# Decoder block: q and k kept dimension-major in scratch, three parts written and repeated on reading

### Which function is being tuned?

```python
def reference(x, ctx_1024, mask, ...):
    x = x + attn(_layernorm(x), w_qkv, w_proj, b_proj)
    x = x + xattn(_layernorm(x), ctx_1024, ctx_1024, mask, Wq, Wk, Wv, Wo)
    x = x + ffn(_layernorm(x), w_gate, w1, w3, w2)
    return x

# attn: qkv = x @ w_qkv; q, k = rope(q), rope(k)
#       softmax(q k^T / sqrt(8)) v, heads joined, @ w_proj + b_proj
# xattn: q from x, k and v from ctx, causal and padding mask, softmax, @ Wo.T
# ffn: top-2 gates by softmax, sum of silu(x w1_e) * (x w3_e) @ w2_e
```

### What was edited?

The columns of the q and k weights are reordered on chip, so that a projected tile has its 128 partitions as (dimension, head) instead of (head, dimension); the rotary tables are loaded in the same order, and the cross weights are reordered as they are copied. Scratch holds, for each attention, q and k and part, 8 rows of 16 heads x 128 tokens (4 KB). A write carries three parts; the copies that repeated parts in SBUF are gone, and the reads place a part in each slot that needs it, three reads for q and three for k. Cross queries use the buffer of the self queries, whose rows between the parts and the maximum are set afresh by a transfer from SBUF; the expert buffers, which shared space with the self queries, have their own, and their waits for the last self scores are gone. The constants are loaded in three transfers instead of one.

```diff
+PARTS = 3
+HI, MID, LO = 0, 1, 2
+Q_SLOTS = [(0, HI, HI + 1, 3), (3, MID, LO + 1, 1), (5, MID, MID + 1, 1)]
+K_SLOTS = [(0, MID, LO + 1, 1), (2, HI, HI + 1, 3), (5, MID, MID + 1, 1)]
+STACKED = 16 * (len(Q_SLOTS) + len(K_SLOTS))
...
-        parts = sb("parts", [P, 2, 16, P], BF16)
+        parts = sb("parts", [P, 2, 2, PARTS, P], BF16)
...
-        q_room = sb("q_room", [P, NB, NH * P], BF16)
-        q_rows = q_room[0:ROWS, :, :].rearrange("p b (h t) -> p b h t", h=NH)
-        qx_rows = sb("qx_rows", [ROWS, NB, NH, P], BF16)
+        q_rows = sb("q_rows", [ROWS, NB, NH, P], BF16)
...
-        scratch = nc.dram_tensor("scratch", (NA, 2, P, SLOTS, P), BF16, kind="Internal").ap()
+        scratch = nc.dram_tensor("scratch", (NA, 2, PARTS, DH, NH * P), BF16, kind="Internal").ap()
...
-                    sp.dma_start(consts[:], const).then_inc(in_const, 16)
+                    sp.dma_start(consts[:, 0:C_COS], const[:, 0:C_COS]).then_inc(in_const, 16)
                     sp.dma_start(wqkv_sb[:], w_qkv).then_inc(in_wqkv, 16)
+                    sp.dma_start(consts[:, C_IOTA:NCONST], const[:, C_IOTA:NCONST]).then_inc(in_small, 16)
+                    sp.dma_start(trig[:], const[:, C_COS:C_IOTA].rearrange("(h d) c -> d h c", d=DH)).then_inc(in_trig, 16)
...
-            def read_rows(n, q_to):
+            def read_rows(n):
 
                 sp.wait_ge(written[n], 16)
-                for t, to in enumerate((q_to, k_rows)):
-                    sp.dma_start(to[0:QK_ROWS, n % NB, :, :],
-                                 scratch[n, t].rearrange("(h d) s t -> (d s) h t", d=DH)).then_inc(stacked[n], 16)
+                for t, (to, slots) in enumerate(((q_rows, Q_SLOTS), (k_rows, K_SLOTS))):
+                    for slot, part, end, times in slots:
+                        count = (end - part) * times
+                        src = scratch[n, t, part:end].rearrange("s d x -> (s d) x")
+                        if times > 1:
+                            src = src.unsqueeze(0).to_broadcast([times, DH, NH * P])
+                        sp.dma_start(to[DH * slot:DH * (slot + count), n % NB, :, :], src).then_inc(stacked[n], 16)
...
                 sp.wait_ge(lo_done if n < NB else lox_done, n % NB + 1)
-                sp.wait_ge(rep_done if n < NB else repx_done, n % NB + 1)
-                sp.dma_start(scratch[n].rearrange("a p s t -> p a (s t)"),
-                             tile[:, 0:2 * SLOTS, :].rearrange("p (a s) t -> p a (s t)", a=2)).then_inc(written[n], 16)
+                sp.dma_start(scratch[n].rearrange("a s d (h t) -> (d h) (a s) t", t=P),
+                             tile.rearrange("p a s t -> p (a s) t")).then_inc(written[n], 16)
...
                     sp.wait_ge(sb_ready, NU * (b + 1))
-                    read_rows(NB + b, qx_rows)
+                    sp.dma_start(q_rows[PAD_ROW:SHIFT_ROW + 2, b, :, :], fresh_rows[:]).then_inc(stacked[NB + b], 16)
+                    read_rows(NB + b)
...
-            def repeat(tile):
-
-                by8 = tile.rearrange("p (a s) t -> p a s t", a=2)
-                dve.tensor_copy(by8[:, :, 1:3, :], by8[:, :, 0:1, :].to_broadcast([P, 2, 2, P]))
-                return dve.tensor_copy(tile[:, 5:12:6, :], tile[:, 3:8:4, :])
-
-            def repeat_self(p):
-                dve.wait_ge(mid_done, p + 1)
-                repeat(parts[:, p % 2]).then_inc(rep_done, 1)
...
-            src = wqkv_sb[:, 0:2 * P].rearrange("p (h s j) -> p h s j", s=2, j=DH // 2)
-            dst = wswap[:].rearrange("p (h s j) -> p h s j", s=2, j=DH // 2)
-            dve.tensor_copy(dst[:, :, 0, :], src[:, :, 1, :])
-            dve.tensor_copy(dst[:, :, 1, :], src[:, :, 0, :]).then_inc(w_swapped, 1)
+            src = wqkv_sb[:, 0:2 * P].rearrange("p (a h d) -> p a d h", a=2, d=DH)
+            dst = wqk[:].rearrange("p a (d h) -> p a d h", d=DH)
+            dve.tensor_copy(dst[:, 0:2], src)
+            dve.tensor_copy(dst[:, 2:4, 0:DH // 2], src[:, :, DH // 2:DH])
+            dve.tensor_copy(dst[:, 2:4, DH // 2:DH], src[:, :, 0:DH // 2]).then_inc(w_swapped, 1)
...
-            pool.wait_ge(in_const, 16)
+            pool.wait_ge(in_small, 16)
             inverse_std(norm_groups[0], 1)
...
-                    if 0 <= u - QX_CLEAR < NB:
-                        clear(qx_rows, u - QX_CLEAR, qx_zero)
+                    if (n, g) == (1, 3):
+                        pool.memset(fresh_rows[:].bitcast(U32), 0).then_inc(fresh_zero, 1)
+                        pool.wait_ge(fresh_zero, 1)
+                        pool.memset(fresh_rows[0:1, :].bitcast(U32), ONES).then_inc(fresh_one, 1)
```

More of the change, by code:

```diff
@@ L75 @@
 SHIFT_ROW = 64
+FRESH = SHIFT_ROW + 2 - PAD_ROW
 BIG = 1e30
@@ L104, in decoder_block @@
         causal_f = consts[:, C_CAUSAL:C_CAUSAL + P]
-        cos_t = consts[:, C_COS:C_COS + P]
-        sin_t = consts[:, C_SIN:C_SIN + P]
+        trig = sb("trig", [P, 2 * P], F32)
+        cos_t, sin_t = trig[:, 0:P], trig[:, P:2 * P]
         iota = consts[:, C_IOTA:C_IOTA + NE]
@@ L113, in decoder_block @@
         pad_rows = sb("pad_rows", [NB, P], BF16)
+        fresh_rows = sb("fresh_rows", [FRESH, NH * P], BF16)
         wqkv_sb = sb("wqkv_sb", [P, 3 * P], F32)
-        wswap = sb("wswap", [P, 2 * P], F32)
+        wqk = sb("wqk", [P, 4, P], F32)
         wproj_sb = sb("wproj_sb", [P, P], F32)
@@ L144, in decoder_block @@
         rest = sb("rest", [P, 2, 2, P], F32)
-        parts = sb("parts", [P, 2, 16, P], BF16)
+        parts = sb("parts", [P, 2, 2, PARTS, P], BF16)
         rest_x = sb("rest_x", [P, 2, 2, P], F32)
-        parts_x = sb("parts_x", [P, 2, 16, P], BF16)
-        q_room = sb("q_room", [P, NB, NH * P], BF16)
-        q_rows = q_room[0:ROWS, :, :].rearrange("p b (h t) -> p b h t", h=NH)
-        qx_rows = sb("qx_rows", [ROWS, NB, NH, P], BF16)
+        parts_x = sb("parts_x", [P, 2, 2, PARTS, P], BF16)
+        q_rows = sb("q_rows", [ROWS, NB, NH, P], BF16)
         k_rows = sb("k_rows", [ROWS, NB, NH, P], BF16)
@@ L175, in decoder_block @@
         gates = sb("gates", [P, NB, NE], F32)
-        hid = q_room[:, 0:2, :].bitcast(F32).rearrange("p r (c t) -> p r c t", c=NC)
-        silu_sb = q_room[:, 2, :].bitcast(F32).rearrange("p (c t) -> p c t", c=NC)
-        w13_sb = q_room[:, 3:7, :].bitcast(F32).rearrange("p r x -> p (r x)").rearrange("p (e a h) -> p e a h", a=2, h=NHID)
+        hid = sb("hid", [P, 2, NC, HB * P], F32)
+        silu_sb = sb("silu_sb", [P, NC, HB * P], F32)
+        w13_sb = sb("w13_sb", [P, NE, 2, NHID], F32)
         w1_sb, w3_sb = w13_sb[:, :, 0, :], w13_sb[:, :, 1, :]
-        scratch = nc.dram_tensor("scratch", (NA, 2, P, SLOTS, P), BF16, kind="Internal").ap()
-        in_const, in_mask, in_wqkv, in_ctx = sem("in_const"), sem("in_mask"), sem("in_wqkv"), sem("in_ctx")
+        scratch = nc.dram_tensor("scratch", (NA, 2, PARTS, DH, NH * P), BF16, kind="Internal").ap()
+        in_const, in_trig, in_small, in_mask, in_wqkv, in_ctx = sem("in_const"), sem("in_trig"), sem("in_small"), sem("in_mask"), sem("in_wqkv"), sem("in_ctx")
         in_wx, in_proj, in_gate = sem("in_wx"), sem("in_proj"), sem("in_gate")
@@ L192, in decoder_block @@
         k_zero, k_ones = sem("k_zero"), sem("k_ones")
-        qx_zero, qx_ones = sem("qx_zero"), sem("qx_ones")
+        fresh_zero, fresh_one = sem("fresh_zero"), sem("fresh_one")
         v_zero, v_one = [sem("v_zero0"), sem("v_zero1")], sem("v_one")
@@ L201, in decoder_block @@
         qkv_ready, rope_done, v_ready, v_taken = sem("qkv_ready"), sem("rope_done"), sem("v_ready"), sem("v_taken")
-        sum_done, hi_done, rest_done, mid_done, lo_done, rep_done = (
-            sem("sum_done"), sem("hi_done"), sem("rest_done"), sem("mid_done"), sem("lo_done"), sem("rep_done"))
+        sum_done, hi_done, rest_done, mid_done, lo_done = (
+            sem("sum_done"), sem("hi_done"), sem("rest_done"), sem("mid_done"), sem("lo_done"))
         qkvx_ready, hix_done, vx_taken = sem("qkvx_ready"), sem("hix_done"), sem("vx_taken")
-        restx_done, midx_done, lox_done, repx_done = sem("restx_done"), sem("midx_done"), sem("lox_done"), sem("repx_done")
+        restx_done, midx_done, lox_done = sem("restx_done"), sem("midx_done"), sem("lox_done")
         written = [sem(f"written{n}") for n in range(NA)]
@@ L238, in decoder_block @@
         FIRST_SPLITS = [(NA - 2, 2), (NA - 1, 3)]
-        QX_CLEAR = 8
         GATE_STEP, GATE_ITEM = (NA - 1, 2), 4
@@ L298, in put_shift @@
                 sp.wait_ge(sa_ready, NU * (n + 1))
-                rows = q_rows if n < NB else qx_rows
-                sp.dma_start(rows[SHIFT_ROW:SHIFT_ROW + 2, n % NB, :, :], shift[:, n % 2, :])\
+                sp.dma_start(q_rows[SHIFT_ROW:SHIFT_ROW + 2, n % NB, :, :], shift[:, n % 2, :])\
                     .then_inc(shifted[n], 16)
@@ L305, in stack_self @@
                 sp.wait_ge(q_zero[p], 1)
-                read_rows(p, q_rows)
+                read_rows(p)
             for p in range(START - 2):
@@ L319, in _ @@
                     if b == 0:
```

(70 more changed lines are left out.)

### What did one profiled run look like?

One profiled execution on the slowest core, in us unless ns is written; L12 is line 12 of the kernel. 1 busy time (PEld: TensorE's weight loads), 2 busy tenths in 40 slices (PEclk: granted clock), 3 DMA queues, 4 the chain that ended last, 5 costly groups with the idle time before them and its releaser, 6 DMA issues.

```text
span 223.4 us, 5115 instructions
## 1 busy us (share of the span) xinstructions
PE 196.5 (88%) x1812; PEld 153.7 (69%) x1812; DVE 161.2 (72%) x457; ACT 104.7 (47%) x228; POOL 102.5 (46%) x155
## 2 busy tenths in 40 slices
PE   0589448979589999999999979999999999999993
PEld 0489336766367776767666646578998889888893
DVE  6788977769988787789888874676655755564554
ACT  7344533456357666656756664542325423223220
POOL 7553372658462222365756656255444334533300
PEclk9999955799799999999999995599999999999999
DMA  5727798775257657666654355000000001000001
GB/s 164 190 75 144 151 160 117 144 144 76 88 104 114 129 121 135 121 137 141 120 98 145 123 151 156 3 0 1 3 0 0 3 0 47 0 3 0 0 1 50
DMA packets 39043, 18.76 MB, mean 84 GB/s; under 512 B 26626, under 2 KB 38890, under 8 KB 39018
## 3 DMA queue, kind: packets, MB, share of 16 engines
q1 hardware_dynamic: 37658, 16.47, 36.3%
q10 hardware_dynamic: 1360, 1.97, 3.0%
HBM read 11.35 MB, written 6.82 MB: 81 GB/s over the span
## 4 chain that ended last, share of the span: by engine, by line
PE 61%; DVE 12%; issue 3%; POOL 1%; ACT 0%; DVEq 0%; ACTq 0%
PE bank_r L477 13%; PE bank_r L435 7%; PE bank_b L415 4%; PE bank_a L397 4%; PE bank_b L463 3%; PE bank_b L465 3%; PE bank_b L464 3%; PE bank_a L463 3%; PE bank_a L464 3%; PE bank_a L465 3%; PE bank_m L545 3%; PE bank_a L401 2%; PE bank_m L518 2%; DVE neg_max L782 2%; DVE xn L772 1%
## 5 line engine op out<-in xcount | busy, mean ns | idle before, releaser
L782 DVE TENSOR_REDUCE neg_max<-bank_a 128x4 f32<-128x512 f32 x64 | 43.0, 677 | 2.9 <-PE bank_a L397 2.9
L709 ACT ACTIVATE probs<-bank_b 128x512 f32<-128x512 f32 x64 | 37.7, 598 | 12.7 <-PE bank_b L415 12.3
L477 PEld LDWEIGHTS bank_r<-w_sb,q_room 128*128 128x128 f32 x256 | 30.7, 192 | 1.2
L477 PE MATMUL bank_r<-w_sb,q_room 128*128 128x128 f32 x256 | 31.1, 275 | 0.0
L435 PE MATMUL bank_r<-probs,v_aug 128*32 128x128 f32 x512 | 29.3, 304 | 0.0
L1102 POOL TENSOR_SCALAR_AFFINE_SELECT probs<-probs 128x512 f32<-128x512 f32 x32 | 20.8, 657 | 12.9 <-ACT probs L709 12.6
L657 ACT ACTIVATE q_room<-bank_a 128x512 f32<-128x512 f32 x16 | 9.6, 599 | 36.1 <-PE bank_a L465 36.1
L1069 POOL TENSOR_SCALAR w_hi<-q_room 128x512 fp32r<-128x512 f32 x14 | 8.7, 620 | 31.5 <-PE bank_b L465 31.5
L901 DVE SCALAR_TENSOR_TENSOR res<-bank_r,gates,res 128x128 f32<-128x128 f32 x64 | 18.0, 345 | 6.2 <-PE bank_r L477 6.2
L889 DVE TENSOR_TENSOR q_room<-bank_b,q_room 128x512 f32<-128x512 f32 x16 | 11.1, 692 | 11.4 <-ACT q_room L657 11.4
L889 DVE TENSOR_TENSOR q_room<-bank_a,q_room 128x512 f32<-128x512 f32 x16 | 11.0, 690 | 11.4 <-ACT q_room L657 11.4
(11 more groups left out here) (149 smaller groups left out, 455.8 us busy)
## 6 DMA issues: line engine op xcount, KB each, us to landing
k_rows<-scratch SPq DMA_DIRECT2D x16, 192.0 KB, 4.5
scratch<-parts_x SPq DMA_DIRECT2D x8, 384.0 KB, 3.9
q_room<-in_L_ffn_w_dram SPq DMA_DIRECT2D x8, 256.0 KB, 3.0
scratch<-parts ACTq DMA_DIRECT2D x5, 384.0 KB, 3.9
q_room<-scratch SPq DMA_DIRECT2D x8, 192.0 KB, 3.9
qx_rows<-scratch SPq DMA_DIRECT2D x8, 192.0 KB, 3.9
scratch<-parts SPq DMA_DIRECT2D x3, 384.0 KB, 3.1
w_sb<-in_L_ffn_w_dram SPq DMA_DIRECT2D x4, 256.0 KB, 3.8
```

The lines of the kernel that those rows point to most:

```text
L477: mm = pe.matmul(bank_r[k % 2][:, bb * P:(bb + 1) * P], hid[:, k % 2, c, bb * P:(bb + 1) * P], w2_sb[:, k % NE, c, :], start=(c == 0), sto ...
L709: act.activation(probs[:, u % PR, :], bank_b[u % 2][:, :], ACT.Exp, scale=SCALE)\
L782: dve.tensor_reduce(neg_max[:, n % 2, g * GH:(g + 1) * GH], bank_a[u % 2][:, :].rearrange("p (h k) -> p h k", h=GH), AX.X, ALU.max, negate ...
```

### How fast was the old version?

| | |
|---|---|
| median of 3 runs | 225.74 us (225.51, 225.74, 226.88) |
| the profiled execution | span 223.4 us, first to last instruction; no other time was taken of it |
| TensorE matmul busy | 196.5 us (88%) |
| VectorE, ScalarE, GpSimd busy | 161.2, 104.7, 102.5 us |
| DMA, the queue of loads and scratch | 37,658 packets, 16.47 MB, 36.3% of 16 engines |
| mean granted TensorE clock | 0.938 of full speed |

### What was expected?

The prediction took TensorE as the bound from 64 to 104 us and busy DMA engines in the opening; 9 us gained there less 1 us at the start gave 225.7 - 8 = 217.7 us, 8 in 10 between 211 and 225.5.

### What happened to the run time?

Run time went up by 3.8%.

The changed kernel takes 234.0 us (median of 4 runs, 233.06 to 236.53), 1.038 times the kernel before (95% interval 1.030 to 1.046): slower, where 217.7 us was forecast. The profiled execution took 233.5 us by the device's time, with a span of 231.5 us; its TensorE, VectorE, ScalarE and GpSimd were busy for 196.9, 147.2, 104.8 and 97.0 us, and the load queue moved 21,050 packets, 14.87 MB, in 23.7% of 16 engines' span.

What follows compares the result with a forecast made beforehand.

Steps and rivals of the forecast that it cites:

- less DMA time per layer in the opening: From 20 to 35 us, DMA engines 96% busy: half the bytes written and 4 KB reads should shorten DMA time; unsized alone.
- the 9 us of gain taken from 20 to 64 us: From 20 to 64 us: a little over half of about 17 us recoverable idle and slow clock, before 1 us start cost.
- Past 64 us all is a shift: After 64 us: later work only moves earlier; TensorE, busy 39.13 of 40 us to 104 us, cannot be shortened.
- The way named for a slower end, six serial issues: Opening's six layers: four more issues at 0.52 us, 2.1 us a layer, about 230 us; any slower end 0.10.
- the 8 us forecast: Whole kernel: 9 us gained between 20 and 64 us less 1 us added at the start, 225.7 to 217.7 us.

### Why was the prediction wrong?

**The main cause: two of the six reads of each attention have the repeat of 3 as their outermost dimension, and such a read moves its 24 rows three at a time.** The write behind the reads lands late, in 4.0 us, and this together with six issues makes the transfers of a layer longer than TensorE's work on it. With those two reads alone turned, the 8 rows outside and the repeat inside, the kernel took 218.6 us instead of 234.0 (0.972 times the kernel before, 0.955 to 0.988). Issues, bytes, packet sizes, buffers and waits stayed the same (the scores did not, but with all six reads reordered so that they do, the kernel took 217.4 us); the median landing of the writes behind the reads fell from 4.0 to 2.7 us, and the 4 KB packets in flight most often numbered 8 instead of 3. With one read each for q and k, which leaves out the right order of the parts and so the right scores, the repeat of 2 took 217.6 us as the inner dimension and 292.6 us as the outer one, with two packets in flight. And with the writes issued ahead of the six reads and not behind them, the writes of the cross attentions landed in 2.4 us instead of 4.0.

The Trainium skill, DMA: Bandwidth & Descriptors, Rules for kernel authors, states this: a leading broadcast of c copies keeps a transfer on at most c engines. The trace agrees, with 3 and 2 packets in flight. The section Why a DMA increments its semaphore by 16 and not by 1 adds that the number is the largest up to 16 that divides the outer dimension of both sides; the 8 (8 rows into 24) and 12 (24 rows into 48) seen here agree with that too.

**How it reaches the end.** SyncE's queue holds a ring: write of the next attention's parts, its landing, the reads that wait for it, the next write. With about 4 us of landing and 3.1 us of six issues a cross layer took 7.42 us, against 6.35 us before, when TensorE set the pace; nine attentions lost 0.98 us each, 8.8 us in all. With the triple reads turned the same six issues fit into 6.38 us. Landing and issues count as a sum: with two reads instead of six and the repeat inside, the writes of the cross attentions still landed in 3.8 us, but the issues took 1.6 us, and the kernel took 217.6 us. So in the ring fewer issues did as well as an earlier landing; fewer issues with the triple reads left as they were stayed untried.

**The step that failed: "less DMA time per layer in the opening".** This was the ground for the 9 us of gain taken from 20 to 64 us. It was argued that half the bytes written and reads in 4 KB rows instead of 256-byte pieces would land sooner. The DMA engines' busy share did fall, from 96% to 39% between 20 and 35 us, but the first scores came at 25.09 us instead of 22.24 (22.84 with the triple reads turned): a read that moves three rows at a time leaves the other engines idle, so a lower share came with later rows. At the fourth attention, 67 us into the kernel, 0.5 us of the 9 were left; with the triple reads turned it was 6.0. The outer dimension of the new reads stood in the diff and did not enter the sum.

**"Past 64 us all is a shift" failed too.** It took TensorE's 39.13 of 40 us as a limit that nothing in the change could touch. But TensorE set the pace only while a turn of the ring took less than its 6.35 us; once the ring grew to 7.42 us, TensorE was busy for 35.85 of 40 us and waited for rows 16.6 us in all.

**The way named for a slower end, six serial issues, was half of the cause, in another place.** Any slower end was given a chance of 0.10, and this way 2.1 us a layer for four more issues in the opening, and 230 us. The six issues took 3.1 us instead of 0.88, and since a write of the cross attentions landed in 4.0 us against 3.9 before, they are what made the ring longer than in the kernel before. But the longer ring cost its time behind the fourth attention and not in the opening, and with the repeat inside, six issues gave 217.4 and 218.6 us and two gave 217.6: on their own they cost nothing that can be told apart here. They count only beside the late landing. In the old layout, where a write of the cross attentions lands in 3.9 us, cutting each read into three cost 2.4% (1.4 to 3.4%; 228.5 us).

**What held.** The copies of parts are gone from VectorE (161.2 to 147.2 us busy) and from the chain. Once the reads are spread, the change gives part of the 8 us forecast: 0.972 and 0.976 times the kernel before, some 6 us of 225.7, with intervals from 0.955 to 0.993. Of the 15.4 us that the turned reads win over the changed kernel, the traces put 5.5 us before the end of the fourth attention (61.83 us instead of 67.30) and 9.6 us into the nine attentions after it.

**What stays open.** Issuing the next write ahead of the reads was expected to hide the landing and made the kernel slower, 240.1 us. The queue then waited 12.4 us for GpSimd's parts with the reads behind it, and TensorE still waited 17.9 us for rows; how much of the loss is which was not separated. Nor was it separated how much of what the spread reads gain is due to the layout and how much to the copies that are gone.

### What carries over to other kernels?

Before costing a transfer, look at the outermost dimension of both sides: a repeat placed there leaves the transfer as many packets in flight as there are copies (3 and 2 here), and the write issued behind it landed late (4.0 and 9.5 us, against 2.7 with the repeat of 3 inside); put the repeat inside and the rows outside. A falling DMA share is no sign of faster transfers; time from issue to landing is. And where a write, its landing and dependent reads share one in-order queue, add the turn up and compare it with the pace of the engine that sets the time, even if that engine is 98% busy now.

### What did the runs show that was not expected?

- Transfers can set the pace at a low share: with the repeat of 2 outside, the DMA engines were 20% busy between 64 and 104 us, while TensorE waited 54.8 us for rows over the run and its granted clock in that window was 0.80.
- The price of an issue depends on its shape: 0.72 us for a read that repeats a part three times, 0.31 to 0.45 us for plain ones; with all reads in the order of dimension first, the six issues had a median of 0.65 us, and this cost no time that can be told apart (217.4 us against 218.6).
- The Trainium skill, DMA: Bandwidth & Descriptors, Issuing engines are not separate DMA queues, calls the time to start a transfer usually small beside the transfer. The trace agrees for one transfer: an issue took 0.31 to 0.72 us, and a write landed in 4.0 us or, behind spread reads, in 2.7. But issues in one queue add up: the six of an attention took 3.1 us, about as long as the landing.
